# Second layer's blocks: one semaphore per step, written-out orders on three engines, and silu built from tanh

**Trace summary.** One profiled execution on the slowest core, in us unless ns is written; L12 is line 12 of the kernel. 1 busy time (PEld: TensorE's weight loads), 2 busy tenths in 40 slices (PEclk: granted clock), 3 DMA queues, 4 the chain that ended last, 5 costly groups with the idle time before them and its releaser, 6 DMA issues.

```text
span 476.1 us, 10009 instructions
## 1 busy us (share of the span) xinstructions
PE 386.1 (81%) x2633; PEld 276.5 (58%) x2634; DVE 268.5 (56%) x1050; ACT 242.8 (51%) x738; POOL 197.3 (41%) x264
## 2 busy tenths in 40 slices
PE   3799999999999926998698884667776788999930
PEld 3356566656666515998698871433535356777720
DVE  4756888788878872565433324445542625566624
ACT  1388788888878812655344543424433213444410
POOL 3521344355344362454334552054341512666640
PEclk9999999999999965999989996757986799999975
DMA  7302999886887013887476533210000111333217
GB/s 162 53 25 95 391 266 201 216 191 150 213 195 171 25 39 88 214 216 207 132 206 172 160 114 113 67 34 29 28 29 18 34 46 45 81 82 81 77 19 254
DMA packets 64671, 58.80 MB, mean 124 GB/s; under 512 B 6442, under 2 KB 53303, under 8 KB 64368
## 3 DMA queue, kind: packets, MB, share of 16 engines
q1 hardware_dynamic: 59888, 49.77, 41.8%
q0 software_dynamic: 4736, 8.47, 5.3%
HBM read 36.12 MB, written 23.39 MB: 125 GB/s over the span
## 4 chain that ended last, share of the span: by engine, by line
PE 69%; DVE 9%; issue 7%; DMA 6%; POOL 4%; ACT 2%; SPq 1%; DVEq 0%; POOLq 0%
PE bank L681 11%; PE bank L806 7%; PE bank L811 7%; PE bank L970 6%; PE bank L690 5%; PE bank L704 4%; PE bank L935 2%; DMA xt<-layer_rows 2%; PE bank L926 2%; PE bank L927 2%; POOL layer_rows L608 2%; PE bank L987 2%; PE bank L988 2%; PE bank L978 2%; PE bank L876 1%
## 5 line engine op out<-in xcount | busy, mean ns | idle before, releaser
L1015 ACT ACTIVATE ps<-bank,ntop 128x128 f32<-128x128 f32 x256 | 73.4, 378 | 13.1 <-DVE ntop L1232 13.1
L1082 ACT ACTIVATE hT<-bank,w 128x128 f32<-128x128 f32 x176 | 51.0, 368 | 56.7 <-PE bank L806 56.3
L681 PE MATMUL bank<-qexp 128*128 128x512 f32 x128 | 67.9, 613 | 3.2 <-POOL qexp L596 2.7
L661 POOL DMA_INDIRECT layer_outputs<-w_all x40 | 38.9, 971 | 39.4 <-DVE w_all L1595 20.9
L806 PE MATMUL bank<-xT,w 128*128 128x128 f32 x352 | 49.7, 287 | 5.1 <-issue 4.4
L649 POOL DMA_INDIRECT layer_rows<-rows_all,places x32 | 31.1, 973 | 53.7 <-DVE rows_all L1518 45.2
L690 PEld LDWEIGHTS bank<-ident,ps 128*128 128x128 f32 x256 | 31.9, 141 | 33.2 <-issue 29.5
L806 PEld LDWEIGHTS bank<-xT,w 128*128 128x128 f32 x352 | 45.2, 201 | 6.9 <-issue 6.7
L1024 ACT ACTIVATE pT<-bank 128x512 f32<-128x512 f32 x64 | 38.6, 603 | 19.8 <-PE bank L690 18.4
L811 PE MATMUL bank<-w_all,hT 128*128 128x128 f32 (+1 forms) x352 | 48.3, 282 | 0.5 <-issue 0.5
L1231 DVE TENSOR_REDUCE mx<-bank 128x4 f32<-128x512 f32 x64 | 43.8, 684 | 7.6 <-PE bank L681 6.0
(11 more groups left out here) (270 smaller groups left out, 776.5 us busy)
## 6 DMA issues: line engine op xcount, KB each, us to landing
w<-in_L_ffn_w_dram SPq DMA_DIRECT2D x44, 258.0 KB
layer_rows<-fill SPq DMA_DIRECT2D x10, 910.0 KB, 8.9
w_all<-in_L_ffn_w_dram SPq DMA_DIRECT2D x24, 256.0 KB, 4.6
qexp<-layer_outputs SPq DMA_DIRECT2D x8, 512.0 KB, 4.6
xt<-layer_rows SPq DMA_DIRECT2D x45, 65.0 KB
w_all<-layer_rows SPq DMA_DIRECT2D x40, 65.0 KB, 1.8
xfT<-in_xfT_dram SPq DMA_DIRECT2D x16, 128.0 KB, 2.8
layer_rows<-fill SPq DMA_DIRECT2D x25, 65.0 KB, 11.4
```

The source lines that it names most:

```text
L661: g.indirect_dma_start(ys1_dram, bass.IndirectOffsetOnAxis(ap=xt1[r][:, P:P + 1].bitcast(U32), axis=0), yb1[r][:, :], None, bounds_check=Y ...
L681: pe.matmul(psA[g % 2][:, :], qexp[b % 2][:, g, :], kexp[b % 2].rearrange("p g k -> p (g k)"), start=True, stop=True).then_inc(a_in_ps, 1)
L1015: m = s.activation(ps[g % 2][:, t, :], psA[g % 2][:, t * P:(t + 1) * P], ACT.Exp, bias=ntop[:, h:h + 1])
L1082: s.activation(hT[r % 2][:, c, :], banks[c][:, 0:P], ACT.Gelu, bias=w1[r][:, F0 + c:F0 + c + 1]).then_inc(gelu_done, 1)
```

**Starting point.**

| | before |
|---|---|
| time, median of 3 runs (lowest to highest) | 479.05 us (478.87 to 483.51) |
| the profiled execution: its time / its span | 477.95 us / 476.1 us |
| TensorE busy, share of the span | 386.1 us, 81% |
| VectorE busy | 268.5 us, 56% |
| ScalarE busy | 242.8 us, 51% |
| GpSimd busy | 197.3 us, 41% |
| blocks of the second layer, from its first block's turned x2 to the last shared sum | 288.6 to 392.3 us |
| TensorE on the chain that ended last | 69% |

**Reference program.**

```python
attn_in = jnp.tanh(jnp.einsum('bsd,da->bsa', hidden, W1) + b1)
scores = jnp.einsum('bsa,a->bs', attn_in, v)
masked_scores = jnp.where(mask, scores[:, None, :], NEG_INF)
p = jax.nn.softmax(masked_scores, axis=-1)
pooled = jnp.einsum('bjl,bld->bjd', p, hidden) / cnt[..., None]
...
logits = x.astype(jnp.float32) @ gate_w.astype(jnp.float32).T
scores = jax.nn.softmax(logits, axis=-1)
topk_w, topk_i = jax.lax.top_k(scores, K)
topk_w = topk_w / (topk_w.sum(-1, keepdims=True) + 1e-20) * SCALE
...
# each routed expert, and the shared MLP (sw_gate, sw_up, sw_down):
jax.nn.silu(x @ wg) * (x @ wu) @ wd
```

**Patch.** Every step of the block chain gets a semaphore of its own, and its helper is split off, so that each step waits only for what it reads or overwrites. A block's chain lives in one PSUM bank (two alternate by block), its pooled rows and shared result in another, and the shared pieces alternate between two pairs of banks. The loop over steps is replaced by a written-out order of steps for each engine, in which shared pieces stand between the steps of later blocks' chains. In the shared pieces, ScalarE computes t = tanh(z/2) in place of silu(z), and VectorE makes (t + 1) * z and then that * 0.5 * up, since silu(z) = z (1 + tanh(z/2)) / 2. The routed tiles keep the silu of before. The matmuls and their operands are unchanged. `turn_x2` transposes x2, `hidden` makes the tanh's input, `scores_along` the scores; `bend` adds the mask and takes the maximum, `exps` and `weigh` make the weights.

```diff
-        x2T = part(4)
+        x2T = [part(4), part(23)]
...
-        plT = [part(7 + i) for i in range(2)]
+        plT = [part(n) for n in (7, 8, 14, 15)]
...
+        ps_chain, ps_rows = banks[4:6], banks[6:8]
+        ps_gate, ps_up = (banks[0], banks[2]), (banks[1], banks[3])
...
-                pool.wait_ge(b_act, BACK_ACT * k + 3)
-                pool.wait_ge(b_dve, BACK_DVE * k + 5)
+                pool.wait_ge(ro_ready, k + 1)
+                pool.wait_ge(places_ready, k + 1)
+                pool.wait_ge(gates1_ready, k + 1)
...
+            add_residual(2)
+            add_residual(3)
             for k in range(NB):
-                if k + 2 < NB:
-                    add_residual(k + 2)
                 send_rows(k)
...
+            def turn_x2(k):
+                pe.wait_ge(x2_ready, k + 1)
+                if k >= 2:
+                    pe.wait_ge(places_ready, k - 1)
+                for t in range(BLK):
+                    m = pe.transpose(ps_chain[k % 2][:, t * P:(t + 1) * P], x2[:, BLK * k + t, :], ident[:, :])
+                m.then_inc(x2T_in_ps, 1)
+
+            def hidden(k):
+                pe.wait_ge(x2T_ready, k + 1)
+                pe.matmul(ps_chain[k % 2][0:A1, :], w1c, x2T[k % 2], start=True, stop=True).then_inc(th_in_ps, 1)
+
+            def scores_along(k):
+                pe.wait_ge(th_done, k + 1)
+                pe.matmul(ps_chain[k % 2][:, :], vB, th[:, :], start=True, stop=True).then_inc(bend_in_ps, 1)
+
...
+            def turn_weights(k):
+                pe.wait_ge(pn_ready, k + 1)
...
+            def pooled_turned(k):
+                pe.wait_ge(pnT_ready, k + 1)
...
+            def pooled_rows(k):
+                if k >= 2:
+                    pe.wait_ge(shared_in, k - 1)
+                for t in range(BLK):
+                    m = pe.matmul(ps_rows[k % 2][:, t * P:(t + 1) * P], pnT[:, t * P:(t + 1) * P], x2[:, BLK * k + t, :], start=True, stop=True)
+                m.then_inc(ro_in_ps, 1)
...
+            def logits(k):
+                pe.wait_ge(plT_ready, k + 1)
+                for t in range(BLK):
+                    m = pe.matmul(ps_chain[k % 2][:, t * E1:(t + 1) * E1], plT[k][:, t * P:(t + 1) * P], gate1T, start=True, stop=True)
...
+            def ranks(k):
+                d = ps_chain[k % 2]
+                pe.wait_ge(picks1_ready, k + 1)
...
             def shared(k, c):
                 n = NS1 * k + c
                 f, m = NSH[c]
-                up, down = (banks[2], banks[3]) if c != 1 else (pc[k % 2], pd[k % 2])
-                if c == 1:
-                    if k + 2 < NB:
-                        pe.wait_ge(f_dve, k + 3)
-                elif n > 0:
-                    pe.wait_ge(hsh_ready, n - 1 if c == 2 else n)
-                pe.matmul(up[0:m, :], wsg[:, f:f + m], plT[k % 2], start=True, stop=True)
-                pe.matmul(down[0:m, :], wsu[:, f:f + m], plT[k % 2], start=True, stop=True).then_inc(gu_in_ps, 1)
+                pe.wait_ge(plT_ready, k + 1)
+                if n >= 2:
+                    pe.wait_ge(hsh_ready, n - 1)
+                pe.matmul(ps_gate[n % 2][0:m, :], wsg[:, f:f + m], plT[k], start=True, stop=True)
+                pe.matmul(ps_up[n % 2][0:m, :], wsu[:, f:f + m], plT[k], start=True, stop=True).then_inc(gu_in_ps, 1)
...
+            def keep_x2T(k):
+                act.wait_ge(x2T_in_ps, k + 1)
+                if k >= 2:
+                    act.wait_ge(th_in_ps, k - 1)
+                s.activation(x2T[k % 2], ps_chain[k % 2][:, :], ACT.Identity).then_inc(x2T_ready, 1)
+
+            def tanhs(k):
+                act.wait_ge(th_in_ps, k + 1)
+                if k >= 1:
+                    act.wait_ge(bend_in_ps, k)
+                s.activation(th[:, :], ps_chain[k % 2][0:A1, :], ACT.Tanh, bias=b1_col[0:A1]).then_inc(th_done, 1)
+
+            def exps(k):
+                act.wait_ge(bend_ready, k + 1)
+                if k >= 1:
+                    act.wait_ge(pn_ready, k)
+                for t in range(BLK):
+                    m = s.activation(pe_[:, t, :], ms[:, t, :], ACT.Exp, bias=nm[:, t:t + 1], accum_out=psum_[:, t:t + 1])
...
+            def keep_pnT(k):
+                act.wait_ge(pn_in_ps, k + 1)
+                if k >= 1:
+                    act.wait_ge(ro_in_ps, k)
...
+            def keep_plT(k):
+                act.wait_ge(pl_in_ps, k + 1)
+                s.activation(plT[k], ps_chain[k % 2][:, :], ACT.Identity).then_inc(plT_ready, 1)
...
+            def route_exps(k):
+                act.wait_ge(ls_ready, k + 1)
+                if k >= 1:
+                    act.wait_ge(gates1_ready, k)
...
+            def silus(k, c):
...
-                s.activation(sg[n % 2][0:m, :], (banks[2] if c != 1 else pc[k % 2])[0:m, :], ACT.Silu).then_inc(silu_done, 1)
+                s.activation(sg[n % 2][0:m, :], ps_gate[n % 2][0:m, :], ACT.Tanh, scale=0.5).then_inc(silu_done, 1)
...
+            def weigh(k):
+                dve.wait_ge(pool_exp, k + 1)
+                if k >= 1:
+                    dve.wait_ge(pn_in_ps, k)
...
+            def choose(k):
+                dve.wait_ge(lg1_in_ps, k + 1)
+                if k >= 1:
+                    dve.wait_ge(e_done, k)
+                    dve.wait_ge(rank1_in_ps, k)
+                cx.link(v.tensor_copy(l8[:, :, :].rearrange("p b e -> p (b e)"), ps_chain[k % 2][:, 0:BLK * E1]))
...
+            def find_places(k):
+                r0, d = BLK * E1, ps_chain[k % 2]
+                dve.wait_ge(rank1_in_ps, k + 1)
...
+            def route_gates(k):
+                dve.wait_ge(e_done, k + 1)
...
             def shared(k, c):
                 n, m = NS1 * k + c, NSH[c][1]
                 dve.wait_ge(silu_done, n + 1)
                 if k > 0:
                     dve.wait_ge(out_acc, k)
-                v.tensor_tensor(hsh[c][0:m, :], sg[n % 2][0:m, :], (banks[3] if c != 1 else pd[k % 2])[0:m, :], ALU.mult).then_inc(hsh_ready, 1)
+                cx.link(v.scalar_tensor_tensor(out=sg[n % 2][0:m, :], in0=sg[n % 2][0:m, :], scalar=1.0, in1=ps_gate[n % 2][0:m, :], op0=ALU.add, op1=ALU.mult))
+                v.scalar_tensor_tensor(out=hsh[c][0:m, :], in0=sg[n % 2][0:m, :], scalar=0.5, in1=ps_up[n % 2][0:m, :], op0=ALU.mult, op1=ALU.mult).then_inc(hsh_ready, 1)
```

More of the change, by code:

```diff
@@ L858, in _ @@
             down(E0 - 1 + nr * RING, RING - 1, w2_extra(round_word(pe, nr - 1), RING - 1))
[L861 to L915, removed]
@@ L939, in _ @@
             pe.wait_ge(pool_const, ALL_CONSTS)
[L940 to L949, removed]
+            turn_x2(0)
+            hidden(0)
+            scores_along(0)
+            turn_x2(1)
+            turn_weights(0)
+            hidden(1)
+            pooled_turned(0)
+            scores_along(1)
+            logits(0)
+            pooled_rows(0)
+            shared(0, 0)
+            ranks(0)
+            shared(0, 1)
+            turn_weights(1)
+            turn_x2(2)
+            pooled_turned(1)
+            hidden(2)
+            logits(1)
+            shared(0, 2)
+            pooled_rows(1)
+            scores_along(2)
+            ranks(1)
+            shared(1, 0)
+            shared_down(0)
+            turn_x2(3)
+            shared(1, 1)
+            hidden(3)
+            shared(1, 2)
+            turn_weights(2)
+            scores_along(3)
+            pooled_turned(2)
+            pooled_rows(2)
+            logits(2)
+            shared_down(1)
+            ranks(2)
+            turn_weights(3)
+            shared(2, 0)
+            pooled_turned(3)
+            shared(2, 1)
+            logits(3)
+            pooled_rows(3)
+            shared(2, 2)
+            ranks(3)
+            shared(3, 0)
+            shared_down(2)
+            shared(3, 1)
+            shared(3, 2)
+            shared_down(3)
             words = [None] * (TILES1 // 8)
@@ L1109, in back @@
[L1109 to L1122, removed]
@@ L1555, in _ @@
             cb.join()
+            bend(0)
             for t in ht1:
@@ L1558, in _ @@
             dve.wait_ge(ht1_zero, 2)
[L1559 to L1563, removed]
[L1564 to L1575 removed]
+            mixing(1)
+            weigh(0)
+            mixing(2)
+            bend(1)
+            choose(0)
+            weigh(1)
+            route_gates(0)
+            find_places(0)
+            shared(0, 0)
+            shared(0, 1)
+            mixing(3)
+            choose(1)
+            shared(0, 2)
+            route_gates(1)
+            find_places(1)
+            bend(2)
+            shared(1, 0)
+            shared_sum(0)
+            weigh(2)
+            shared(1, 1)
+            shared(1, 2)
+            bend(3)
+            choose(2)
+            weigh(3)
+            find_places(2)
+            shared_sum(1)
+            route_gates(2)
+            shared(2, 0)
+            choose(3)
+            shared(2, 1)
+            route_gates(3)
+            find_places(3)
+            shared(2, 2)
+            plan1()
+            shared(3, 0)
```

(4 more changed lines are left out.)

228 lines of the change are left out of this document (130 added, 98 removed).

**After the run.** The edit saved 5.7% of the run time.

| | before | changed |
|---|---|---|
| time, median (lowest to highest) | 479.27 us (478.87 to 483.51, 4 runs) | 452.64 us (451.89 to 453.65, 4 runs) |
| ratio to before, 95% interval | | 0.9427 (0.9371 to 0.9483) |
| profiled execution: time / span | 477.95 / 476.1 us | 453.65 / 451.9 us |
| first turned x2 of block 0, start | 288.4 us | 290.8 us |
| last shared sum, end | 393.06 us | 365.07 us |

The change takes 26.6 us off the median. Of the profiled spans (24.2 us apart), the blocks give 29.0 us, 2.4 us are lost ahead of them (the same code there started its first turned x2 at anything from 288.0 to 291.8 us in the profiles of the changed kernel and of its twelve variants, so this is scatter between executions and no effect) and 2.4 us are lost in the tile stage, whose code was not touched.

The account below looks back on a forecast made before the run. The order was taken to bound the 103.7 us stretch, with shared pieces passing between engines one at a time and no engine full. About 20 us idle and 4 us clock: 479.0 - 24 = 455 us, 8 of 10 cases between 446 and 464.

Parts of the forecast that it names:

- two terms: Between first pooled block and expert tiles: about 20 us of TensorE's idle time goes, 4 us more from a higher clock.
- a stage that was taken as unchanged: The tile stage behind the blocks' stretch was to stay as it is.
- idle and clock terms: TensorE in the blocks' stretch: about 20 of 29.9 us idle goes; denser work at a higher clock gives 4 us.
- clock term: TensorE in the blocks' stretch, mean granted clock 0.77: a higher clock on denser work gives 4 us.
- about four table loads of 1.28 us: ScalarE in the blocks' stretch: about four loads removed, perhaps two delaying anything; VectorE's 8.2 us of added products mostly beside the path.
- strongest way to the other side: Blocks' stretch: in-order queues wait as long as before, nothing overlaps, 8.2 us of products on the path: 487 us; slower: 0.03.
- The sends: GpSimd's 32 row sends take about 41 us; the last eight, 10 us, beside the last shared pieces, cost nothing or 2 us.

**Why the prediction was right.**

The time lay at 452.6 us against a forecast of 455 us (446 to 464), by a mechanism that was right in its main step. That the number is so close is in part luck: the blocks gave 5 us more than their two terms, and a stage that was taken as unchanged took 2.4 us back.

**The main cause, as forecast: the written-out orders.** The prediction was that in-order engines left each other idle in the blocks, and that shared pieces placed in the gaps of later blocks' chains would take the stretch from 104 to 80 us. Counted from the first turned x2 to the first routed tile, it went from 104.8 to 75.8 us. With the same semaphores, banks and silu by tanh, but the steps in the old loop's order, the kernel took 490.2 us; with the new orders 452.6 us. With the silu left as it was, the orders took it from 479.2 to 453.3 us, 25.9 us, which is the whole gain but 0.7 us.

**The semaphores and banks alone: nothing.** In the old order, with the silu of before, they gave 479.2 us, a ratio of 1.001 (0.999 to 1.004). They were given no term of their own, and the gain was put on the order. They are what the new order needs in order to be written down.

**The size of the idle and clock terms.** About 20 us of TensorE's idle time in the stretch were to go and 4 us more by a higher clock. By the windows it was 17 us of idle time (30.8 to 13.9 us) and 12 us of shorter busy time for the same matmuls (74.0 to 61.9 us, granted clock 0.77 to 0.90). The clock term was mis-sized by a factor of three: 4 us forecast, 12 us measured. The gaps that the orders filled had also slowed the matmuls behind them.

**The silu by tanh: no gain in the new orders, a loss in the old.** The prediction had about four table loads of 1.28 us go, perhaps two of them counting, for 8.2 us of products on VectorE beside the path. Four went (six in the stretch before, two after). With silu back on ScalarE and one product less in each piece, in the new orders, ten loads ran in place of two and the time was 453.3 us, 0.7 us above the changed kernel, with ranges that overlap (452.86 to 453.77, 451.89 to 453.65). Two effects stand against each other in that. With the first product alone left out the kernel took 452.0 us, and from there silu with its eight more loads cost 1.3 us (451.09 to 452.73 against 452.86 to 453.77). The product itself was worth 0.6 us of the 8.2 us that VectorE saved: TensorE is busy for 95% of the middle, and at the end the row sends hide it. The second half of this shows in the last shared sum, which came 3.7 us earlier (70.6 for 74.3 us behind the first turned x2) while the first tile came 0.4 us earlier.

In the kernel before, the tanh alone cost 10.3 us by the medians (490.4 against 480.0 us). The prediction's strongest way to the other side was 487 us, if nothing overlaps and the products stand on the path. That is near what this part of the change does without the new orders, but not all for its reason: filler matmuls ahead of the groups down took 4.9 us of it back, so about half of the 10 us was the clock.

**The sends: forecast at nothing or 2 us, measured 1.8 us, with a consequence that was missed.** In the changed kernel the shared work ends at 365.1 us and the first tile starts at 366.6 us, behind GpSimd's queue of 16 sends at 1.27 us each, the landing and the first load. With the last eight sends left out, the stretch was 1.8 us shorter. But the whole was 4.3 us shorter (448.4 us), and this is the step of the prediction that failed: "The tile stage behind it stays as it is." TensorE stood idle for 2.12 us ahead of the last group down (1.40 before) and for 2.27 us ahead of the tiles (0.83 before), the granted clock was 0.66 in their first 10 us for 1.00 before, and the tile stage took 85.3 us for 82.9. With four matmuls of no use put into the two waits ahead of the tiles the clock was 1.00, the stage 82.8 us and the whole 449.4 us.

The sum then: blocks 29.0 us in place of 24, less 2.4 us in the tile stage, less 2.4 us of scatter ahead of the blocks, is 24.2 us between the profiled spans; between the medians it is 26.6 us.

What stays open: whether an order exists that brings the sends of the third block earlier without leaving gaps. The one that was tried, with the chains of the last two blocks ahead of shared pieces, took 459.4 us, but it also put the tile plan ahead of shared products on VectorE, and TensorE's longest wait there, 4.83 us, is for a product behind the plan; the chains were not tried without that. And where exactly the second half of the tanh's 10 us in the old order goes was not followed product by product.

**What to carry to other kernels.**

When several in-order engines share a chain with a side branch, write the order out so that the side work lies in the chain's gaps; finer semaphores only permit this (1.001 alone, 0.945 with the orders and nothing else changed). Count TensorE's idle gaps twice: once as time, once for the clock of the matmuls behind them, and where a gap of some 2 us must stay ahead of dense work, try matmuls of no use in it (452.6 to 449.4 us here). Work that an engine finishes earlier is worth nothing, and can cost, while another queue sets the start of the next stage: with the shared pieces done 2.8 us sooner and the sends as before, the first tile came 0.4 us sooner, and the tile stage took 85.2 us for 82.8 at a clock of 0.66 for 1.00 in its first 10 us (medians 451.5 for 449.4 us, with ranges that overlap). When an order is rewritten, look on every engine for a long step that now stands ahead of something short that another engine needs: 4 us of planning on VectorE left TensorE waiting for 4.83 us.

**What the runs showed of the hardware that was not expected.**

- The granted clock reacts to a small change of a wait. Ahead of the groups down a wait of 1.40 us left all four at 2.94 us and a clock of 1.00; a wait of 2.12 us was followed by groups of 4.2 to 4.6 us at a clock of 0.63 to 0.68 in three cases of four. With the wait cut to 0.40 us or less by filler matmuls they took 2.84 to 2.94 us again. A wait of 2.12 us did not always do it (the first of the four groups kept 2.94 us). That idle time of TensorE lowers its clock from 2.4 to 1.2 GHz is in the Trainium skill, page TensorE: Matmul & The Clock Gate, section Part 1: The HAM clock gate; the trace agrees (mean clock 1.00 over a group behind the shorter wait, 0.63 behind the longer).
- What two waits in a row do shows at the start of the tile stage. With 1.40 us ahead of the last group down and 0.83 us ahead of the tiles the clock in their first 10 us was 1.00 (the kernel before, and the run with silu and without the last sends); with 2.12 and 0.83 us it was 0.83, with 2.12 and 2.27 us 0.66, with no wait and 2.92 us 0.66, and with 0.40 and 0.51 us 1.00.
- Filler matmuls pay: 4 of them in waits that were there anyhow took 3.2 us off the kernel (2.0 us by the ratios to the kernel before), and 8 of them 4.9 us off the kernel in the old order. One of them (128x512) takes about 0.86 us at full clock: three more lengthened a group from 1.88 to 4.46 us.
- A table load takes 1.28 us and, in the rows looked at, nothing else: an activation that has nothing to wait for starts within 0.02 us of its end. Eight of them more on an engine with slack, 10.3 us, cost 1.3 us (452.0 to 453.3 us).
- One indirect send of 128 rows holds GpSimd for 0.97 us plus 0.30 us until the next, so 32 of them are 41 us, and 16 in a row set the start of the tiles in the changed kernel.
